# A graph layer on one core: the degrees' maximum and reciprocal taken on one column in 32, between two 32x32 block transposes

## The diff under test

The degrees in `deg` are the same in all partitions of a block of 32. The new `finish` transposes `deg` by VectorE in 32x32 blocks into `tmp`, so that one column of each block holds the 32 degrees of that block. Maximum and reciprocal are taken on those columns alone (16 of 512, or 8 of 256), into a small tile `inv`. A second transpose reads `inv` with every column repeated 32 times and writes the full width again. The three instructions after that stay as they are. Each `finish` has seven instructions in a chain instead of five.

```diff
-    STEPS = 4
+    STEPS = 6
+    SQ = 32
...
+        inv_sb = sb("inv_sb", [P, C // SQ])
...
             def finish(n, columns, aggregated, ready, root=roots[0]):
                 width = columns.stop - columns.start if isinstance(columns, slice) else C
-                tmp, here = tmp_sb[:, 0:width], x_t[:, columns]
+                tmp, here, inv = tmp_sb[:, 0:width], x_t[:, columns], inv_sb[:, 0:width // SQ]
+                squares = tmp.rearrange("p (b j) -> p b j", j=SQ)
                 dve.wait_ge(deg_ready, n + 1)
-                nc.vector.tensor_scalar(tmp, deg[:, 0:width], 1.0, None, ALU.max).then_inc(finish_chain, 1)
+                nc.vector.transpose(tmp, deg[:, 0:width]).then_inc(finish_chain, 1)
                 dve.wait_ge(finish_chain, n * STEPS + 1)
-                nc.vector.reciprocal(tmp, tmp).then_inc(finish_chain, 1)
+                nc.vector.tensor_scalar(inv, squares[:, :, 0], 1.0, None, ALU.max).then_inc(finish_chain, 1)
                 dve.wait_ge(finish_chain, n * STEPS + 2)
+                nc.vector.reciprocal(inv, inv).then_inc(finish_chain, 1)
+                dve.wait_ge(finish_chain, n * STEPS + 3)
+                nc.vector.transpose(tmp, inv.unsqueeze(2).to_broadcast([P, width // SQ, SQ])).then_inc(finish_chain, 1)
+                dve.wait_ge(finish_chain, n * STEPS + 4)
                 dve.wait_ge(*ready)
                 nc.vector.tensor_tensor(tmp, aggregated[:, 0:width], tmp, ALU.mult).then_inc(finish_chain, 1)
...
```

More of the change, by code:

```diff
@@ L451, in finish @@
                 width = columns.stop - columns.start if isinstance(columns, slice) else C
-                tmp, here = tmp_sb[:, 0:width], x_t[:, columns]
+                tmp, here, inv = tmp_sb[:, 0:width], x_t[:, columns], inv_sb[:, 0:width // SQ]
+                squares = tmp.rearrange("p (b j) -> p b j", j=SQ)
                 dve.wait_ge(deg_ready, n + 1)
-                nc.vector.tensor_scalar(tmp, deg[:, 0:width], 1.0, None, ALU.max).then_inc(finish_chain, 1)
+                nc.vector.transpose(tmp, deg[:, 0:width]).then_inc(finish_chain, 1)
                 dve.wait_ge(finish_chain, n * STEPS + 1)
-                nc.vector.reciprocal(tmp, tmp).then_inc(finish_chain, 1)
+                nc.vector.tensor_scalar(inv, squares[:, :, 0], 1.0, None, ALU.max).then_inc(finish_chain, 1)
                 dve.wait_ge(finish_chain, n * STEPS + 2)
+                nc.vector.reciprocal(inv, inv).then_inc(finish_chain, 1)
+                dve.wait_ge(finish_chain, n * STEPS + 3)
+                nc.vector.transpose(tmp, inv.unsqueeze(2).to_broadcast([P, width // SQ, SQ])).then_inc(finish_chain, 1)
+                dve.wait_ge(finish_chain, n * STEPS + 4)
                 dve.wait_ge(*ready)
                 nc.vector.tensor_tensor(tmp, aggregated[:, 0:width], tmp, ALU.mult).then_inc(finish_chain, 1)
-                dve.wait_ge(finish_chain, n * STEPS + 3)
+                dve.wait_ge(finish_chain, n * STEPS + 5)
                 dve.wait_ge(root_ready, n + 1)
                 nc.vector.tensor_tensor(tmp, tmp, root[:, 0:width], ALU.add).then_inc(finish_chain, 1)
-                dve.wait_ge(finish_chain, n * STEPS + 4)
+                dve.wait_ge(finish_chain, n * STEPS + 6)
                 nc.vector.scalar_tensor_tensor(here, tmp, 0.0, here, ALU.max, ALU.add).then_inc(finished, 1)
```

## What the kernel has to compute

```python
h = jnp.maximum(_layernorm(x, axis=-1), 0.0)          # x: (8192, 64) float32
deg = jnp.sum(adj, axis=1, keepdims=True)             # adj: (8192, 8192) float32, zeros and ones
nb_agg = adj @ h / jnp.maximum(deg, 1.0)
out = jnp.concatenate([h, nb_agg], axis=1) @ W.T      # W: (64, 128)
return x + jax.nn.relu(out)
```

## Where the time went without the edit

| what | value |
|---|---|
| time, median of 3 runs | 649.64 us (649.52 to 649.69) |
| profiled execution | 649.43 us, span 647.6 us |
| DVE busy | 561.3 us (87%), 309 instructions |
| PE busy | 554.0 us (86%), 2644 matmuls |
| ACT busy | 49.0 us (8%) |
| HBM read | 270.60 MB, 421 GB/s over the span |
| reciprocals (line 456) | 9, 27.0 us in all |
| maxima (line 454) | 9, 5.6 us in all |

### Profiler output for the unedited kernel

The page is one execution under the profiler, slowest core; times in us unless marked ns, Lnnn a source line. Parts: engine busy times, 40 slices in busy tenths (PEclk is TensorE's granted clock), DMA queues, the critical chain, the costliest instruction groups (busy, mean ns, idle before and its releaser), DMA issues.

```text
span 647.6 us, 6436 instructions
## 1 busy us (share of the span) xinstructions
PE 554.0 (86%) x2644; PEld 187.8 (29%) x2644; DVE 561.3 (87%) x309; ACT 49.0 (8%) x84; POOL 3.0 (0%) x21
## 2 busy tenths in 40 slices
PE   3899989788697886888788798887988999899996
PEld 2643322222222222222222232222322443222322
DVE  6999797978989699896998969899697996969997
ACT  5530000000000000000000000000002411000000
POOL 1000000000000000000000000000000000000000
PEclk9799999999998999989998989989998999989999
DMA  9999999999999999999999999999999999999993
GB/s 356 431 432 431 428 431 433 427 433 431 431 433 435 431 431 431 433 431 429 431 433 431 435 433 429 433 433 432 429 435 433 426 432 434 426 426 424 426 418 136
DMA packets 13293, 272.88 MB, mean 421 GB/s; under 512 B 1760, under 2 KB 2016, under 8 KB 4064
## 3 DMA queue, kind: packets, MB, share of 16 engines
q1 hardware_dynamic: 11664, 270.54, 97.4%
q10 hardware_dynamic: 1616, 2.16, 0.9%
HBM read 270.60 MB, written 2.10 MB: 421 GB/s over the span
## 4 chain that ended last, share of the span: by engine, by line
DMA 57%; PE 39%; DVE 2%; issue 0%; ACT 0%; SPq 0%; DVEq 0%
DMA ring<-adj 52%; PE agg L574 19%; PE agg L585 9%; PE x_tr L597 6%; DMA ring<-adj_parts 4%; PE p_mm L548 2%; PE x_tr L638 1%; PE x_tr L606 1%; PE x_tr L536 1%; DMA proj<-x 1%; DVE proj L386 1%; PE h_tr L536 0%; DVE neg_mean L383 0%; PE deg L626 0%; DVE tmp_sb L456 0%
## 5 line engine op out<-in xcount | busy, mean ns | idle before, releaser
L574 PE MATMUL agg<-ring,proj 128*64 128x512 f32 x1792 | 406.1, 607 | 59.8 <-DMA ring<-adj 58.8
L428 DVE TENSOR_TENSOR acc<-acc,ring 128x2048 f32<-128x2048 f32 x142 | 325.5, 2292 | 45.3 <-DMA ring<-adj 40.0
L574 PEld LDWEIGHTS agg<-ring,proj 128*64 128x64 f32 x1792 | 126.5, 139 | 333.1 <-issue 245.6
L428 DVE TENSOR_TENSOR lead<-lead,ring 128x2048 f32<-128x2048 f32 x46 | 105.4, 2292 | 18.6 <-DMA ring<-adj 16.7
L585 PE MATMUL agg<-ring,x_t 128*64 128x512 f32 x192 | 45.5, 615 | 3.4 <-DMA ring<-adj_parts 2.7
L597 PE MATMUL x_tr<-ring,ones 128*32 128x512 f32 x224 | 28.9, 662 | 11.8 <-DMA ring<-adj 11.7
L314 ACT COPY agg_sb<-agg 128x512 f32<-128x512 f32 x9 | 5.3, 586 | 441.9 <-PE agg L574 400.4
L456 DVE RECIPROCAL tmp_sb<-tmp_sb 128x512 f32<-128x512 f32 (+1 forms) x9 | 27.0, 2998 | 0.3
L428 DVE TENSOR_TENSOR lead<-ring 128x2048 f32<-128x2048 f32 x9 | 20.6, 2290 | 3.1 <-DMA ring<-adj 2.6
L585 PEld LDWEIGHTS agg<-ring,x_t 128*64 128x64 f32 x192 | 13.3, 141 | 34.0 <-issue 32.3
L428 DVE TENSOR_TENSOR acc<-lead,ring 128x2048 f32<-128x2048 f32 x9 | 20.6, 2290 | 0.5 <-issue 0.2
(11 more groups left out here) (83 smaller groups left out, 151.8 us busy)
## 6 DMA issues: line engine op xcount, KB each, us to landing
ring<-adj SPq DMA_DIRECT2D x56, 4096.0 KB, 29.1
ring<-adj_parts SPq DMA_DIRECT2D x8, 2048.0 KB, 24.9
ring<-adj_parts SPq DMA_DIRECT2D x2, 4096.0 KB, 29.2
ring<-adj_parts SPq DMA_DIRECT2D x6, 1024.0 KB, 24.9
proj<-x SPq DMA_DIRECT2D x4, 512.0 KB, 5.8
out<-x_t ACTq DMA_DIRECT2D x7, 256.0 KB, 14.2
ring<-adj_parts SPq DMA_DIRECT2D x3, 512.0 KB, 27.0
ring<-adj_parts SPq DMA_DIRECT2D x2, 256.0 KB, 22.2
```

The source lines that it names most:

```text
L428: nc.vector.tensor_tensor(to[:, :], so_far[:, :], piece(j), ALU.add).then_inc(pieces_added, grown)
L574: last = nc.tensor.matmul(agg[half * D:(half + 1) * D, :], proj_of((k * S + i) * TP + t), at[:, t, half, :], start=(k == i == t == 0), sto ...
```

## Measured

Change in run time: -0.13%.

On one chip the kernel before took 649.58 us (median of 22 runs) and the changed one 648.71 us (22 runs). The ratio is 0.9987, with a 95% interval of 0.9981 to 0.9993: faster by 0.87 us, or 0.13%. The span of the profiled execution went from 647.6 to 646.8 us, its own time from 649.43 to 648.56.

The account below looks back on a forecast made before the run. The adjacency load stream was taken to bound most of the span, with only the last `finish` call setting the end. Its chain going from 2.25 to 1.36 us saves 0.89, giving 648.75 us, between 648.35 and 649.4.

Parts of the forecast that it names:

- the shorter chain in the last call of `finish`: Last call of `finish`, from maximum to multiply: VectorE's 2.25 us becomes 1.36, saving 0.89, the only saving counted.
- The loop gives nothing: Seven full-width calls of `finish`: what they save is slack on VectorE, which waits 40.0 us for loads; counted as nothing.
- The price of the new chain: New chain before the multiply: 0.46 + 0.20 + 0.24 + 0.46 = 1.36 us, with 0.04 us between instructions.
- The feared case: Transposes in `finish`: float32 takes about four times the maximum per element, some 1.2 us each; chain about 3.0, kernel 650.4 us.
- The fixed cost: Maximum and reciprocal in `finish`: about 0.15 us each is fixed, giving 0.16 and 0.20 us on 8 columns.
- The other wait: Multiply in the last call: joined aggregate ends at 642.73, before new reciprocals at 643.23; would cap saving at about 1.35 us.
- a saving in the first half-width call: First of two half-width calls of `finish`: counted as nothing, since TensorE works on without a gap behind it.

## Review

### Why the prediction was right

The forecast was 648.75 us; the changed kernel took 648.71 us, 0.87 us less than the 649.58 of the kernel before on the same chip. The main cause is the shorter chain in the last call of `finish`, the only one that the end waits for: from its first VectorE instruction behind the degree matmuls to the multiply it took 1.41 us instead of 2.25. A maximum (0.42 us) and a reciprocal (1.75) on 256 columns became two transposes (0.45 each), and a maximum (0.17) and a reciprocal (0.20) on 8 columns. With the short chain in that call alone the kernel gained the same 0.13% (648.56 against 649.47 us); with it in the other eight calls alone the time stayed (649.30, ratio 0.9998). The measured gain has an interval of 0.45 to 1.23 us, so that the two times agree to 0.04 us is in part luck; what the traces bear out is the chain, 0.89 us less by the forecast and 0.84 measured.

- **The loop gives nothing.** `finish` runs seven times on 512 columns and twice, in the last group, on 256. The forecast counted what is saved in the seven and in the first of the two as nothing, since VectorE waits for loads there or TensorE sets the pace. VectorE's busy time fell by 17.1 us and its waits for loads before the accumulating adds rose by 12.8. Adding 6.8 us of VectorE work to each of the six calls in the loop cost nothing that could be measured (ratio 1.0004, 0.9994 to 1.0013), so VectorE had time to spare there before the change. With 13.5 us more per call the one run took 26 us longer, 4.4 a group, so about 9 us a group were to spare.
- **The price of the new chain.** The forecast said 1.36 us and the trace shows 1.41. A transpose was taken as a plain pass of 0.42 us and measured 0.45; the small maximum was taken as 0.16 and measured 0.17, and the small reciprocal as 0.20, which it was. The feared case, transposes four times as long, would have needed 1.2 us each. A further column cost a transpose 1.01 ns and a maximum 1.04. The Trainium skill, Vector Engine (DVE) Microarchitecture Reference, section 3.8, says that the transposing front end is pipelined to sustain one element per cycle and lane; the trace agrees, in that a transpose cost no more per column than a plain pass.
- **The fixed cost.** Reading it off as the part of an instruction that does not shrink with the columns, from two widths, gave the cost of an instruction on 8 columns to about 0.01 us (0.16 and 0.20 forecast, 0.17 and 0.20 measured). It is also why the change gains 0.84 us and not the 1.75 of the reciprocal: two instructions that cost 0.17 and 0.20 us for 8 columns, a second full pass, and two more gaps between instructions.
- **The other wait does not bind.** The multiply also needs the joined aggregate from TensorE; it was ready at 642.71, 0.55 us before the multiply. With the maximum folded into the multiply, and its own instruction left out, the multiply came a further 0.21 us nearer to the degrees, 1.20 us behind the start of the chain.
- **The end is one for one.** Two more reciprocals in the last call of the kernel before, 3.6 us, made it 3.7 us slower (653.14 against 649.47). Without this a shorter chain could have been given back at the store.
- **What the forecast did not see.** It counted a saving in the first half-width call as nothing. That is right, but the slack behind that call was small: of two more reciprocals there, 3.6 us, 2.8 reached the end (1.8 to 3.8), and the timeline puts what was absorbed at about 0.5 us. Room on VectorE in the last group is therefore worth something when TensorE's work is moved into it: with the short chain, the maximum folded into the multiply and one piece's degrees added by VectorE instead of TensorE, the kernel took 647.71 us against 649.71 before. The same move without the short chain took 651.07, the median of two groups of times (four from 649.35 to 649.80, eight from 650.88 to 651.43).

### What to carry to other kernels

When a value is the same over every block of 32 partitions and a slow elementwise operation stands in a chain at the very end, transposing blocks so that it runs on one column in 32 can pay where its cost per column is several times that of a pass (here 6.25 ns against 1.04) and the columns are enough to pay for two more instructions and a second pass; price it from rows of two widths, which give the fixed part and the part per column. Look for the one call that the end waits for and count only that; the same saving in stages limited by loads becomes waiting. Then ask what the freed engine can take over from the engine that does set the end: here that was worth about 1 us, as much again as the change itself.

### What the runs showed of the hardware

TensorE's clock at the start of the last stage differed between executions. These are windows of two profiles, the kernel before and the kernel before with the moved piece (start:end, length, TensorE busy and instructions, granted clock, DMA share, GB/s):

```profile
566.00:570.00 4.00, 1.83 (x6) 0.72 1.03 442
570.00:574.00 4.00, 4.00 (x20) 0.86 0.95 410
```

```profile
566.00:570.00 4.00, 1.91 (x10) 1.00 1.01 434
570.00:574.00 4.00, 4.00 (x19) 1.00 0.95 410
```

In both, TensorE was busy for less than half of the first window, since it waited for a load until 568; then it ran without a gap. In one the clock was at the lower of its levels, 1.2 GHz, for part of that time and in the other at 2.4 GHz throughout. The same 24 matmuls behind the wait took 6.82 us (568.17 to 574.99 in the chain of the kernel before) and 5.37 us, a difference of 1.45 us. That is more than the change gained, and the runs of the kernel before spread over 1.5 us (648.56 to 650.01). That the clock makes this spread was not shown for runs without a profile; the spread is why 22 runs on either side, and the timeline, were needed to see 0.87 us. Seven of the profiles, the changed kernel's among them, show 6.78 to 7.07 us for these matmuls and five show 5.37. What the clock gives there need not reach the end: in the profile with two more reciprocals in every call of the loop the 24 matmuls were done 1.13 us earlier than in the kernel before (573.86 against 574.99), but TensorE then waited 1.1 us for one of the last loads, and the last degree matmuls began at 641.47 instead of 641.18.
